# Cross-attention with part of the softmax exponential on VectorE: a row of five operations a step, one lone unit in six on ScalarE, and four probability buffers

### What is the reference?

```python
x = x + cross_attention(layernorm(x), ctx, mask)     # 16 heads of 8, 1024 queries, 6404 keys
#   logits = einsum('bhqd,bhkd->bhqk', q * SCALE, k); masked keys are -inf
#   attn = softmax(logits); out = einsum('bhqk,bhkd->bhqd', attn, v); out @ Wo.T + bo
x = x + ffn(layernorm(x))
#   rms_norm, router over 8 experts, top 2, softmax of the two scores;
#   u, gate = split(xn @ w_up[e].T); h = u * silu(gate); out = sum of weight * (h @ w_down[e].T) + skip
```

### What was edited?

- The share of ScalarE goes from one lone unit in ten to one in six.
- VectorE begins each step by taking the step's lone unit out of PSUM (into one of two buffers, before there was one). Then it does the next five operations of a row that runs on over the steps, six operations a unit, which interleaves the end of one unit with the start of the next. Six steps have thirty places for the thirty operations of five units. A unit's last operation falls two steps after the one that took it.
- The sums of a second tile come three steps behind its scores instead of two, and the probabilities have four buffers a tile instead of three.
- At a new pair of heads, TensorE leaves the first tile's sums out in step 1; in step 2 it finishes the old pair's sums, waits for the copy of bank 7, and does the first-tile sums of two steps. VectorE copies bank 7 in step 2 after three of its five operations.

```diff
@@ -70,7 +70,7 @@
 
 def act_takes(g):
 
-    return g % 10 == 6
+    return g % 6 == 5
 
 
...
-        probs = sb("probs", [P, 6 * UNITS * BANK])
-        probs_a = [probs[:, k * UNITS * BANK:(k + 1) * UNITS * BANK] for k in range(3)]
-        probs_b = [probs[:, k * UNITS * BANK:(k + 1) * UNITS * BANK] for k in range(3, 6)]
+        probs = sb("probs", [P, 8 * UNITS * BANK])
+        probs_a = [probs[:, k * UNITS * BANK:(k + 1) * UNITS * BANK] for k in range(4)]
...
-        whole = free[:, 0:BANK].bitcast(I32)
+        whole = [free[:, (7 * k) * BANK:(7 * k + 1) * BANK].bitcast(I32) for k in range(2)]
...
@@ -787,21 +787,24 @@
             nc.vector.memset(wo_last, 0.0).then_inc(wo_last_zeroed, 1)
 
 
-            made = []
+
+            lone = [g for g in range(ALL_STEPS) if not act_takes(g)]
 
             def whole_part(g):
+                k = lone.index(g)
                 dve.wait_ge(lone_scored, g + 1)
-                nc.vector.tensor_scalar(whole, banks[:, 4, :], EXP_BIAS, 0.0, ALU.add, ALU.max).then_inc(lone_taken, 1)
-
-            def fraction(g, k):
-                dve.wait_ge(lone_taken, g + 1)
+                nc.vector.tensor_scalar(whole[k % 2], banks[:, 4, :], EXP_BIAS, 0.0, ALU.add, ALU.max)\
+                  .then_inc(lone_taken, 1)
+
+            def fraction(k):
+                dve.wait_ge(lone_taken, lone[k] + 1)
                 links[0] += 1
-                nc.vector.tensor_scalar(frac_i[k % 2], whole, MANT, UNIT_EXP, ALU.bitwise_and, ALU.bitwise_or)\
+                nc.vector.tensor_scalar(frac_i[k % 2], whole[k % 2], MANT, UNIT_EXP, ALU.bitwise_and, ALU.bitwise_or)\
                   .then_inc(vchain, 1)
 
             def exponent(k):
                 links[0] += 1
-                nc.vector.tensor_scalar(expo_i[k % 2], whole, EXPO, None, ALU.bitwise_and).then_inc(vchain, 1)
+                nc.vector.tensor_scalar(expo_i[k % 2], whole[k % 2], EXPO, None, ALU.bitwise_and).then_inc(vchain, 1)
 
             def term(k, d, behind, first=False):
 
@@ -810,10 +813,27 @@
                 nc.vector.scalar_tensor_tensor(poly[k % 2], frac[k % 2] if first else poly[k % 2], EXP_D[d], frac[k % 2],
                                                ALU.add, ALU.mult).then_inc(vchain, 1)
 
-            def finish(g, k, behind):
+            def finish(k, behind):
                 dve.wait_ge(vchain, links[0] - behind)
-                nc.vector.scalar_tensor_tensor(probs_b[g % 3][:, 3 * BANK:4 * BANK], poly[k % 2], EXP_D[0], expo[k % 2],
-                                               ALU.add, ALU.mult).then_inc(lone_done, 1)
+                nc.vector.scalar_tensor_tensor(probs_b[lone[k] % 4][:, 3 * BANK:4 * BANK], poly[k % 2], EXP_D[0],
+                                               expo[k % 2], ALU.add, ALU.mult).then_inc(lone_done, 1)
+
+            def in_row(n):
+
+                k, at = divmod(n, 6)
+                new, old = k < len(lone), k > 0
+                if at == 0 and old:
+                    term(k - 1, 2, 0)
+                elif at == 1 and new:
+                    fraction(k)
+                elif at == 2 and old:
+                    term(k - 1, 1, 1 if new else 0)
+                elif at == 3 and new:
+                    exponent(k)
+                elif at == 4 and old:
+                    finish(k - 1, 1 if new else 0)
+                elif at == 5 and new:
+                    term(k, 3, 0, first=True)
 
             def take_sums(u):
                 dve.wait_ge(pair_summed, u + 1)
@@ -827,34 +847,17 @@
                 dve.wait_ge(den_floored, u + 1)
                 nc.vector.reciprocal(den[:, u, :], den[:, u, :]).then_inc(den_inverted, 1)
 
-            old = None
             for g in range(ALL_STEPS):
                 u, s = divmod(g, STEPS)
-                k = len(made)
                 if act_takes(g):
                     dve.wait_ge(lone_scored, g + 1)
-                    nc.vector.tensor_copy(probs_b[g % 3][:, 3 * BANK:4 * BANK], banks[:, 4, :]).then_inc(lone_taken, 1)
-                    if old is not None:
-                        for d in (2, 1):
-                            term(k - 1, d, 0)
-                        finish(old, k - 1, 0)
-                    new = None
+                    nc.vector.tensor_copy(probs_b[g % 4][:, 3 * BANK:4 * BANK], banks[:, 4, :]).then_inc(lone_taken, 1)
                 else:
                     whole_part(g)
-                    if old is not None:
-                        term(k - 1, 2, 0)
-                    fraction(g, k)
-                    if old is not None:
-                        term(k - 1, 1, 1)
-                    exponent(k)
-                    if old is not None:
-                        finish(old, k - 1, 1)
-                    term(k, 3, 0, first=True)
-                    made.append(g)
-                    new = g
-                old = new
-                if s == 1 and u:
-                    take_sums(u - 1)
+                for n in range(5 * g, 5 * g + 5):
+                    in_row(n)
+                    if n == 5 * g + 2 and s == 2 and u:
+                        take_sums(u - 1)
                 if g == 5:
                     nc.vector.memset(wdown[:, 0, :, :], 0.0)
                     nc.vector.memset(gate[:, :, 0:1], 0.0)
@@ -871,10 +874,8 @@
                         dve.wait_ge(attn_loaded[c], 32)
                         nc.vector.tensor_tensor(attnT[0:STORED, n], attn_raw[0:STORED, n], rden_b[0:STORED, n], ALU.mult)\
                           .then_inc(attn_ready, 1)
-            if old is not None:
-                for d in (2, 1):
-                    term(len(made) - 1, d, 0)
-                finish(old, len(made) - 1, 0)
+            for n in range(5 * ALL_STEPS, 6 * len(lone) + 6):
+                in_row(n)
             take_sums(PAIRS - 1)
             nc.vector.memset(hT[1], 0.0).then_inc(h_ready, 2)
 
@@ -1099,7 +1100,7 @@
                 for unit in range(UNITS):
                     hh, c = divmod(unit, QC)
                     k = 2 * c + hh
-                    unit_sums(unit, u, 2 * s, probs_a[g % 3][:, k * BANK:(k + 1) * BANK], first=s == 0)
+                    unit_sums(unit, u, 2 * s, probs_a[g % 4][:, k * BANK:(k + 1) * BANK], first=s == 0)
 
 
 
@@ -1114,7 +1115,7 @@
                     pe.wait_ge(lone_done, made)
                 for unit in range(UNITS):
                     k = B_AT[unit]
-                    unit_sums(unit, u, 2 * s + 1, probs_b[g % 3][:, k * BANK:(k + 1) * BANK])
+                    unit_sums(unit, u, 2 * s + 1, probs_b[g % 4][:, k * BANK:(k + 1) * BANK])
 
             def sums_rest(u):
                 if u == 0:
@@ -1136,18 +1137,18 @@
                                            qaug[:, u, c * BANK:(c + 1) * BANK], start=u == 0, stop=u == PAIRS - 1)
             ins.then_inc(rest_scored, 1)
             pe.wait_ge(rest_done, 1)
-            for g in range(ALL_STEPS + 2):
+            for g in range(ALL_STEPS + 3):
                 u, s = divmod(g, STEPS)
                 if g < ALL_STEPS:
                     if g:
                         pe.wait_ge(b_done, g)
                     score_lone(g)
 
-                swap = s == 1 and 0 < u < PAIRS
-                if swap:
-                    sums_b(g - 2)
+                new_pair = s if 0 < u < PAIRS else None
+                if new_pair == 2:
+                    sums_b(g - 3)
                     sums_rest(u - 1)
-                elif 1 <= g <= ALL_STEPS:
+                elif new_pair != 1 and 1 <= g <= ALL_STEPS:
                     if g == ALL_STEPS:
                         pe.wait_ge(a_done, g)
                     sums_a(g - 1)
@@ -1157,13 +1158,14 @@
                 if g + 1 < ALL_STEPS:
                     pe.wait_ge(a_done, g + 1)
                     score_a(g + 1)
-                if swap:
+                if new_pair == 2:
                     pe.wait_ge(o_copied, u)
+                    sums_a(g - 2)
                     sums_a(g - 1)
-                elif g >= 2:
-                    if g >= ALL_STEPS:
-                        pe.wait_ge(b_done, g - 1)
-                    sums_b(g - 2)
+                elif g >= 3:
+                    if g > ALL_STEPS:
+                        pe.wait_ge(b_done, g - 2)
+                    sums_b(g - 3)
             sums_rest(PAIRS - 1)
```

More of the change, by code:

```diff
@@ L108, in build @@
         zeros_sb = sb("zeros_sb", [HALF - ROWS, QUERIES], BF16)
-        probs = sb("probs", [P, 6 * UNITS * BANK])
-        probs_a = [probs[:, k * UNITS * BANK:(k + 1) * UNITS * BANK] for k in range(3)]
-        probs_b = [probs[:, k * UNITS * BANK:(k + 1) * UNITS * BANK] for k in range(3, 6)]
+        probs = sb("probs", [P, 8 * UNITS * BANK])
+        probs_a = [probs[:, k * UNITS * BANK:(k + 1) * UNITS * BANK] for k in range(4)]
+        probs_b = [probs[:, k * UNITS * BANK:(k + 1) * UNITS * BANK] for k in range(4, 8)]
         z = sb("z", [P, 2, 4, P])
@@ L576, in exp_lone @@
                 act.wait_ge(lone_taken, g + 1)
```

(6 more changed lines are left out.)

### What does the profiler show before the change?

The page is one execution under the profiler, slowest core; times in us unless marked ns, Lnnn a source line. Parts: engine busy times, 40 slices in busy tenths (PEclk is TensorE's granted clock), DMA queues, the critical chain, the costliest instruction groups (busy, mean ns, idle before and its releaser), DMA issues.

```text
span 966.6 us, 13994 instructions
## 1 busy us (share of the span) xinstructions
PE 799.0 (83%) x5549; PEld 212.8 (22%) x5549; DVE 813.9 (84%) x1668; ACT 708.8 (73%) x511; POOL 35.8 (4%) x59
## 2 busy tenths in 40 slices
PE   3770688888888888888888888888888888869998
PEld 2450111111111111111111111111111111136665
DVE  5890499989998999899989999998999899965444
ACT  1460588988997988898888988988989889912221
POOL 3460000000000000000000000000000000000000
PEclk9995799999999999999999999999999999977999
DMA  9463300010001000100000010001000001000000
GB/s 187 116 159 106 106 16 1 1 54 2 1 1 55 1 2 8 48 1 2 25 31 1 1 35 21 1 1 50 6 1 2 4 1 39 1 0 12 22 33 22
DMA packets 23277, 28.44 MB, mean 29 GB/s; under 512 B 4767, under 2 KB 18819, under 8 KB 22415
## 3 DMA queue, kind: packets, MB, share of 16 engines
q1 hardware_dynamic: 16495, 24.18, 8.6%
q10 hardware_dynamic: 6720, 3.41, 2.0%
HBM read 19.95 MB, written 6.90 MB: 28 GB/s over the span
## 4 chain that ended last, share of the span: by engine, by line
DVE 68%; PE 16%; ACT 10%; DMA 2%; SPq 2%; ACTq 1%; issue 1%; DVEq 0%
DVE ctx_in L810 30%; DVE ctx_in L794 10%; DVE probs L815 10%; DVE ctx_in L804 6%; DVE ctx_in L799 6%; ACT probs L590 5%; PE banks L1208 3%; PE banks L1200 3%; PE banks L1202 3%; ACT probs L585 3%; PE banks L1064 2%; DMA kparts_dram<-probs 2%; PE banks L1094 2%; ACTq L517 1%; DVE probs L836 1%
## 5 line engine op out<-in xcount | busy, mean ns | idle before, releaser
L1094 PE MATMUL banks<-probs,v_all 128*9 128x512 f32 x3200 | 421.1, 599 | 13.6 <-DVE ctx_in L822 10.6
L585 ACT ACTIVATE probs<-banks 128x2048 f32<-128x2048 f32 x200 | 374.7, 1874 | 0.0
L810 DVE SCALAR_TENSOR_TENSOR ctx_in<-ctx_in 128x512 f32<-128x512 f32 x540 | 367.9, 681 | 1.5
L590 ACT ACTIVATE probs<-banks 128x1536 f32<-128x1536 f32 x200 | 290.3, 1451 | 85.0 <-PE banks L1064 83.9
L1064 PE MATMUL banks<-qaug,kaug 52*128 52x512 bf16 x1600 | 250.3, 384 | 93.9 <-DVE ctx_in L794 43.9
L794 DVE TENSOR_SCALAR ctx_in<-banks 128x512 int32<-128x512 f32 x180 | 122.8, 682 | 76.7 <-PE banks L1064 76.7
L1064 PEld LDWEIGHTS banks<-qaug,kaug 52*128 52x128 bf16 x1600 | 66.9, 93 | 484.0 <-ACT probs L590 206.8
L815 DVE SCALAR_TENSOR_TENSOR probs<-ctx_in 128x512 f32<-128x512 f32 x180 | 122.8, 682 | 0.7
L1094 PEld LDWEIGHTS banks<-probs,v_all 128*9 128x9 f32 x3200 | 47.7, 88 | 146.0 <-issue 127.8
L799 DVE TENSOR_SCALAR ctx_in<-ctx_in 128x512 int32<-128x512 int32 x180 | 75.3, 418 | 0.7
L804 DVE TENSOR_SCALAR ctx_in<-ctx_in 128x512 int32<-128x512 int32 x180 | 75.1, 417 | 0.0
(11 more groups left out here) (138 smaller groups left out, 290.9 us busy)
## 6 DMA issues: line engine op xcount, KB each, us to landing
kparts_dram<-probs SPq DMA_DIRECT2D x12, 384.0 KB, 8.0
kaug<-kparts_dram SPq DMA_DIRECT2D x14, 300.2 KB
ctx_in<-ctx ACTq DMA_DIRECT2D x4, 832.0 KB, 18.2
kaug<-kparts_dram SPq DMA_DIRECT2D x14, 200.1 KB
nT<-w_up SPq DMA_DIRECT2D x8, 256.0 KB, 2.6
qaug<-qparts_dram SPq DMA_DIRECT2D x12, 128.0 KB
kaug<-kparts_dram SPq DMA_DIRECT2D x14, 100.1 KB
wdown<-w_down SPq DMA_DIRECT2D x1, 1024.0 KB, 8.5
```

The lines of the kernel that those rows point to most:

```text
L585: nc.scalar.activation(probs_a[g % 3].rearrange("p (b n) -> p b n", n=BANK), banks[:, 0:4, :], ACT.Exp, scale=EXP_SCALE).then_inc(a_done, 1)
L590: nc.scalar.activation(probs_b[g % 3][:, 0:3 * BANK].rearrange("p (b n) -> p b n", n=BANK), banks[:, 4:7, :], ACT.Exp, scale=EXP_SCALE).th ...
L810: nc.vector.scalar_tensor_tensor(poly[k % 2], frac[k % 2] if first else poly[k % 2], EXP_D[d], frac[k % 2], ALU.add, ALU.mult).then_inc(vc ...
L1094: return nc.tensor.matmul(banks[32 * unit:32 * unit + VW, 7, :], v_all[:, tile, 2 * u + unit // QC, :], unit_probs, start=first, stop=Fals ...
```

### How fast was the old version?

| what | value |
|---|---|
| median of 3 runs | 967.32 us (965.25 to 968.64) |
| the profiled execution's own time | 968.4 us |
| its span in the trace | 966.6 us |
| busy share of the span, DVE / PE / ACT | 84% / 83% / 73% |
| busy in the 200 us from 400 to 600 us, DVE / ACT / PE | 188.44 / 176.78 / 174.04 us |
| granted TensorE clock, whole span | 0.966 |
| granted TensorE clock, 400 to 600 us | 1.00 |
| chain that ended last, DVE / PE / ACT | 68% / 16% / 10% |
| ACT idle ahead of instruction b (L590), whole span | 85.0 us, 83.9 of it released by PE |
| PE idle ahead of scores (L1064), whole span | 93.9 us, 43.9 of it released by DVE L794 |
| 0 to 140, 140 to 860 and 860 to 967 us | preparation, nearly all of the attention's steps, the rest with the experts |

### What did the forecast say?

Per attention step it took VectorE at 3.25 us, ScalarE at 3.34 and TensorE close behind at 3.16; 3.34 plus 0.03 for unevenness, 3.37 against 3.64 us over 200 steps, gains 54 us: 912 us, range 898 to 932 us.

### What happened to the run time?

Run time went down by 5.1%.

The changed kernel took 917.74 us (median of 4 runs, 915.27 to 920.65) against 967.58 us for the kernel before: a ratio of 0.9489, 95% interval 0.9448 to 0.953, or 49.8 us less. The profiled execution spans 918.9 us against 966.6 us. Two of the four runs took 915.3 and 915.4 us at a mean granted TensorE clock of 0.971, the other two, one of them the profiled one, 920.1 and 920.7 us at 0.964.

The account below looks back on a forecast made before the run.

Parts of the forecast that it names:

- The forecast gain: Over the attention's 200 steps: 200 x (3.64 - 3.37) = 54 us, all of it on the path.
- The main mechanism: In the attention's steps, 13 or so of 180 units come off VectorE, which is no longer alone as the limit.
- VectorE as the limit before: In the kernel before, VectorE sets the pace in nine attention steps of ten, its seven operations taking 3.68 us.
- The new pace of 3.34 us plus 0.03 for unevenness: Changed attention steps: ScalarE's five of 3.28 us and one of 3.61, plus 0.03 for VectorE's unequal steps, 3.37 us.
- The 3.16 us that the prediction gave TensorE: TensorE's work in the attention's steps, 174.04 us in 55 steps, put close behind the limit.
- The old pace of 3.64 us: Average attention step of the kernel before, 200 us over 55 steps.
- A few us saved at each pair's end: At a pair's end, the new order should save a few us of TensorE's wait.
- The longer tail, one or two us given back: At the end, the longer tail of three steps gives one or two us back.
- The strongest way to the other side: Nearly equal engines hand delays round through lone unit, b and next score; steps above 3.65 us, 970 us; slower 0.03.

### Why was the prediction right, and where it missed?

The prediction was 912 us, with 898 to 932 us as its range; the kernel took 917.74 us. The forecast gain was 6 us too large. The main mechanism was right: VectorE no longer sets the pace of most steps. Which engine sets it in its place was named wrongly, and three smaller terms missed.

**The cause of the gain.** Before the change VectorE set the pace of seven steps in ten: its seven operations on a unit took 3.68 us, and a score into bank 4 had to wait until it had taken the lone unit. Around the step in which ScalarE took the unit, VectorE had time over and could only wait with it. The row spreads VectorE's work evenly over the steps by its fixed order, so that this time is used. Shown by taking the change apart: with ScalarE's share alone raised to one unit in six, the kernel took 965.56 us; with the row and the sums three steps behind but the old share, 940.29 us; with both, 917.74 us; the kernel before took 968 us. So the row brings about 28 us, the share 3 us by itself and about 22 us on top of the row. The share is worth something only once the time it frees is spread over the steps.

**VectorE as the limit before: right, but in fewer steps.** The prediction said nine steps in ten. Seven took VectorE's 3.68 us; the three around ScalarE's own unit took 3.61, 3.28 and 3.55 us. VectorE was busy for 188.44 of 200 us and ScalarE waited 23.3 us there ahead of b. ScalarE's wait fell to 8.4 us, and VectorE's own ahead of its take-outs from 10.8 to 6.7 us.

**The new pace of 3.34 us plus 0.03 for unevenness: the right size, in part for the wrong reason.** It was added up from a ScalarE step of 3.28 us in which nobody held it up and one of 3.61 us with its own lone unit. The steps measured are 3.61 3.28 3.28 3.34 3.27 3.40 us, a mean of 3.36. With ScalarE's exponential of its lone units left out, the step of 3.61 us fell to 3.26 us and the others stayed (909.35 us), so this one is ScalarE's. With the two dependent terms of the row set apart, only the steps of 3.34 and 3.40 us fell, to 3.26 and 3.27 us (912.61 us), so these are VectorE's. The prediction laid its 0.03 us to VectorE's two short operations; with the dependent terms apart these stayed and the unevenness went, so the short operations alone don't make it. The 3.28 us are not ScalarE's, whose a and b take 1.76 and 1.34 us from start to start, 3.1 us together, but TensorE's, which has no wait left in such a step:

```profile
511.04 0.39 PE L1065 MATMUL banks<-qaug,kaug 52*128 52x512 bf16 x2
511.36 1.05 PE L1095 MATMUL banks<-probs,v_all 128*9 128x512 f32 x8
512.34 1.06 PE L1065 MATMUL banks<-qaug,kaug 52*128 52x512 bf16 x6
513.32 1.05 PE L1095 MATMUL banks<-probs,v_all 128*9 128x512 f32 x8
514.30 0.39 PE L1065 MATMUL banks<-qaug,kaug 52*128 52x512 bf16 x2
```

From lone score to lone score it is 3.26 us, filled by two groups of sums and two of scores with no idle time ahead of any. (Timeline of TensorE in the kernel after.) The step of 3.28 us that the prediction read in the kernel before was TensorE's as well:

```profile
507.88 0.39 PE L1064 MATMUL banks<-qaug,kaug 52*128 52x512 bf16 x2 [0.28 <-ACT probs L590]
508.20 1.05 PE L1094 MATMUL banks<-probs,v_all 128*9 128x512 f32 x8
509.18 1.08 PE L1064 MATMUL banks<-qaug,kaug 52*128 52x512 bf16 x6
510.18 1.05 PE L1094 MATMUL banks<-probs,v_all 128*9 128x512 f32 x8
511.17 0.39 PE L1064 MATMUL banks<-qaug,kaug 52*128 52x512 bf16 x2
```

From lone score to lone score these are 3.29 us, again with no wait between them, and ScalarE's b began 1.93 us behind its a (507.70 to 509.63 us) where it needs 1.76. That the sum came out is luck in this point: the number was read off a step that TensorE set, and TensorE sets three of the six new ones, ScalarE one and VectorE two. The 3.16 us that the prediction gave TensorE, its busy time over the steps, are 0.1 us less than what its matmuls take from start to start.

So VectorE's total doesn't set the pace of the six steps together; each step goes by its own slowest engine, to within about 0.1 us: two take-outs 3.47 us apart show as a step of 3.33 us.

**The old pace of 3.64 us: mis-sized.** It was 200 us over 55 steps, and that stretch holds two changes from one pair of heads to the next, which the new pace did not count. The cycle of ten by itself (3.61, 3.28, 3.55 and seven of 3.68 us) is 3.62 us. So 199 steps gain 0.256 us each, 51 us, and not 54.

**A few us saved at each pair's end: wrong.** TensorE's wait for the copy of bank 7 did fall, from 10.6 to 2.4 us in the stage. But the second to seventh pair of heads take 11.8 us more than 25 steps at the pace, where they took 12.3 us more before: half a us is saved in all. It is spread otherwise: before, three of these six pairs took 1.0 us more and three 2.8 to 3.9 us, now each takes 1.7 to 2.4 us. With less work for TensorE in one step and two tiles' sums in the next, the steps at a new pair take 3.15, 4.37 and 4.36 us (the second pair), and ScalarE waits 1.14 and 1.15 us for scores in the last two. In the old kernel, with the sums three steps behind and TensorE's new order at a new pair but not the row, the time rose by 4.7 us (973.05 us). There VectorE copied bank 7 later in its step than the change does, TensorE waited 2.3 us for it, and its clock fell; so that run doesn't price the change's own order.

**The longer tail, one or two us given back: not seen.** From the last a to the end the kernel after takes 121.5 us and the one before 124.5. The last steps themselves got 0.3 us longer, from the last a to the last group of sums. But that group and the 24 matmuls behind it took 7.0 us before, at a granted clock of 0.50 for most of it, and 3.8 us after, at 1.00. The prediction had no term for that.

**What else it left out.** The first pair takes 3.4 us over the pace, and 0.35 before: its steps 1 to 3 took 4.54, 4.55 and 4.54 us, because TensorE ran them at half clock. The granted clock was 0.50 from 113 to 123 us, where the kernel before had 0.77 and 1.00. With the sums two steps behind and the old order at a new pair, but the row and the share as changed, the same stretch had a clock of 1.00 and these steps took 3.26, 3.26 and 3.34 us. Busy time by stretch of the kernel after (length, PE, PEld, DVE, ACT, POOL, then the clock):

```profile
113.00:118.00 5.00, 4.13 (x18) 0.62 (x18) 3.25 (x6) 3.67 (x4) 0.00 (x0) 0.50 0.18 67
118.00:123.00 5.00, 4.28 (x22) 0.65 (x24) 3.63 (x7) 3.67 (x3) 0.00 (x0) 0.50 0.15 64
```

The trace is of a run that took 920.65 us. That the runs of 915 us, with their higher mean clock, lack these slow first steps would fit, but no trace of them shows it.

The last pair takes 2.1 us more over the pace than before, and the first a begins 1.6 us later, as the 16 matmuls ahead of it took 6.59 us and 4.96 before. In all: 51.0 less 4.7 us within the steps of the first pair (3.1), the last (2.1) and those between (0.5 gained), plus 1.4 us outside (3.0 less 1.6), is 47.7, and the spans of the two profiles differ by 47.7 us.

**The strongest way to the other side** was a ring of three nearly equal engines in which each delay is handed on. It didn't happen, but it is real: with the sums of second tiles two steps behind instead of three (and the old order at a new pair that goes with it), a unit's last operation came too late for TensorE, TensorE's next lone score too late for VectorE, and the kernel took 1006.04 us, 88 us more than the change. The pace of its steps, 3.71 us, makes up 69 of them. The third step of distance, which gains nothing in the old kernel, is what lets the row stand.

### What carries over to other kernels?

When one engine sets the pace in most steps and waits in the others, first look for what ties its work to single steps, and only then take work off it: here spreading the work brought 28 us, taking work off without spreading it 3 us, and both 50 us. An order in which results come later needs its consumer moved back by as much, or the delay runs round the ring (88 us here). When a pace is read as a stretch over its steps, leave out what isn't a step from both sides of the difference. When a step's time is read from a trace, look at all engines for the one without a wait in it: the 3.28 us read as ScalarE's were TensorE's.

### What did the runs show of the hardware?

- VectorE operations of 128x512 in f32 last 0.68 us and start 0.60 us apart, also when each waits for an operation two places ahead. An operation that waits for its immediate neighbour starts 0.73 us after it. Setting such pairs apart took 0.08 and 0.13 us off the two steps that VectorE set. The Trainium skill, "VectorE: DVE Perf Modes", section "The DRAIN you can't avoid", says of copies with a semaphore after each that "the semaphore costs nothing extra here". Each of these operations sets one, so no run shows their time without; what the trace adds is that the place of the operation waited for matters, by 0.13 us.
- In the kernel after, TensorE's clock was at its lower level (0.50, or 1.2 GHz) while it did its first matmuls behind a wait of 25.1 us for keys. It was at 1.00 from 109 to 111 us, with TensorE busy for 0.4 of these 2 us, then fell and stood at 0.50 from 112 to 124 us. Eight matmuls of the sums took 1.89 us there where they take 1.05 at full clock. Three steps of 4.55 us in place of about 3.3 are nearly 4 us. The Trainium skill, "TensorE: Matmul & The Clock Gate", Part 1, says that the throttled state is the default and that activity releases it. The rows agree in that the clock is low behind the wait and at 1.00 in the steady steps. The kernel before waited 22.1 us there, fell back to 0.50 too, from 112 to 115 us, and had its clock back sooner, and the kernel with the sums two steps behind had a clock of 1.00 in the same stretch. So how long these steps run slow isn't shown to belong to the change.
- A wait of TensorE for another engine cost more than its own length when the clock fell behind it: after 2.30 us of waiting, 16 matmuls took 3.30 us in place of 1.90, at a granted clock of 0.56 to 0.59 (the old kernel with the sums three steps behind). In the kernel before, a wait of 2.11 us for the same copy was followed by such a fall at 300 us and not at 485 us.
